# Eight PSUM banks for the edge network, look-ups in earlier stages, and a third output buffer in the row pass

## The edit

In the edge network each product gets a pair of banks of its own (psD, psS, psM, psZ, eight in all), a chunk passes through four turns (turned, mixed, deep, late) where it passed through three, the source tiles have six buffers and are loaded three turns ahead, and the normalization reads PSUM without a copy `z`. Of the look-ups, 20 go into the softmax, 144 into the attention sum and 36 stay in the edge network. In the attention sum GpSimd no longer adds the bias `b_p` to `x`: TensorE adds it as a product with a row of ones. The row pass has three buffers of output rows.

```diff
-FOUND_EARLY = 100
+FOUND_SOFT, FOUND_SUM, FOUND_TURN = 20, 144, 2
 SRC_BUFS = 6
+OUT_BUFS = 3
...
# row pass
-            if u > 1 and n == 0:
-                dve.wait_ge(s["stored_out"][b], 16 * (u // 2))
+            if u >= OUT_BUFS and n == 0:
+                dve.wait_ge(s["stored_out"][u % OUT_BUFS], 16 * (u // OUT_BUFS))
...
# softmax0
+        @block.gpsimd
+        def _(pool):
+            for n in range(FOUND_SOFT):
+                find_places(pool, k, n).then_inc(s["found"], 16)
+            pool.wait_ge(s["found"], 16 * FOUND_SOFT)
...
# attention0_sum, GpSimd
-                        pool.tensor_tensor(biased[:, j], x[:, j], c["b_p"][:].unsqueeze(1).to_broadcast([D, T, D]), ALU.add).then_inc(s["biased_ready"], 1)
-                for n in islice(places, FOUND_EARLY // pairs):
-                    find_places(pool, k, n).then_inc(s["found"], 16)
...
+            for n in range(FOUND_SOFT, FOUND_SOFT + FOUND_SUM):
+                find_places(pool, k, n).then_inc(s["found"], 16)
+            pool.wait_ge(s["found"], 16 * FOUND_SUM)
# attention0_sum, TensorE
-                        pe.wait_ge(s["biased_ready"], back.at(b))
-                        pe.matmul(psA[b][:], c["identity"][:], flat(biased, j), start=True, stop=False, skip_group_check=True)
+                        pe.wait_ge(s["loaded_x"][j], 16 * uses(back))
+                        pe.matmul(psA[b][:], c["identity"][:], flat(x, j), start=True, stop=False, skip_group_check=True)
+                        pe.matmul(psA[b][:], c["ones"][0:1, :], c["b_p"][0:1, :].unsqueeze(1).to_broadcast([1, T, D]), start=False, stop=False, skip_group_check=True)
...
# edge_mlp
-        psX, psY = bank("psX"), bank("psY")
+        psD, psS, psM, psZ = bank("psD"), bank("psS"), bank("psM"), bank("psZ")
...
+            for t in range(pairs + 3):
+                turn(*(pair(t + ahead) for ahead in (3, 2, 1, 0, -1, -2, -3)))
...
# edge_mlp, GpSimd
-                for n in islice(places, 9):
+                for n in islice(places, FOUND_TURN):
                     find_places(pool, k, n).then_inc(s["found"], 16)
...
# edge_mlp, TensorE: psS <- src, psD <- dst, psM <- Wb, Wa, psZ <- W1, then identity and hidden_out
+                        pe.wait_ge(s["rst_ready"], deep.at(b))
+                        wait_count(pe, s["x2_ready"], deep.n(b) - 1)
+                        pe.matmul(psZ[b][:], c["L1_gnn_W1"][:], rst[:, b], start=True, stop=True).then_inc(s["hidden_ready"], 1)
...
# edge_mlp, ScalarE
-                        act.activation(flat(z, b), psY[b][:], ACT.Copy).then_inc(s["z_kept"], 1)
...
-                    act.activation(square[:], z[:], ACT.Square).then_inc(s["square_ready"], 1)
+                        act.activation(flat(square, b), psZ[b][:], ACT.Square).then_inc(s["square_ready"], 1)
...
# edge_mlp, VectorE, in order: size(late), dstheld(turned, 0), r and x2(late), dstheld(turned, 1), neigh and rst(mixed)
-                dve.tensor_tensor(x2[:, at:at + 2], z[:], r[:].unsqueeze(3).to_broadcast([D, 2, T, D]), ALU.mult).then_inc(s["x2_ready"], 1)
+                    dve.tensor_tensor(x2[:, late.buf(b)], psZ[b][:].rearrange("p (t f) -> p t f", t=T),
+                                      r[:, b].unsqueeze(2).to_broadcast([D, T, D]), ALU.mult).then_inc(s["x2_ready"], 1)
```

More of the change, by code:

```diff
@@ L679, in __init__ @@
         self.x2 = sb("x2", [D, 2, UT, D])
-        self.x, self.u, self.t, self.x1, self.out = (sb(n, [P, 2, UT, D]) for n in ("x", "u", "t", "x1", "out"))
+        self.x, self.u, self.t, self.x1 = (sb(n, [P, 2, UT, D]) for n in ("x", "u", "t", "x1"))
+        self.out = sb("out", [P, OUT_BUFS, UT, D])
         self.square = sb("square", [P, 2, UT, D])
@@ L730, in store @@
             sp.wait_ge(s["out_ready"], 3 * (u + 1))
-            sp.dma_start(self.rows_of(k.s[3], k.out, u), self.out[0:self.height(u), u % 2]).then_inc(s["stored_out"][u % 2], 16)
+            sp.dma_start(self.rows_of(k.s[3], k.out, u), self.out[0:self.height(u), u % OUT_BUFS]).then_inc(s["stored_out"][u % OUT_BUFS], 16)
     def store_first(self, sp, u):
@@ L983, in dve_out @@
             dve.wait_ge(s[f"full{n}_ready"], u + 1)
-            if u > 1 and n == 0:
-                dve.wait_ge(s["stored_out"][b], 16 * (u // 2))
+            if u >= OUT_BUFS and n == 0:
+                dve.wait_ge(s["stored_out"][u % OUT_BUFS], 16 * (u // OUT_BUFS))
             gain = m["gain"][0:P, b, lo:hi].unsqueeze(2).to_broadcast([P, hi - lo, D])
-            dve.tensor_tensor(self.out[0:P, b, lo:hi], self.bank(u, n)[:, :, 0:D], gain, ALU.mult).then_inc(s["out_ready"], 1)
+            dve.tensor_tensor(self.out[0:P, u % OUT_BUFS, lo:hi], self.bank(u, n)[:, :, 0:D], gain, ALU.mult).then_inc(s["out_ready"], 1)
 def row_pass(k):
     nc = k.nc
-    with stage(nc, "rows", ["index"] + RowPass.SINGLE, RowPass.PAIRED) as s, ExitStack() as ctx:
+    with stage(nc, "rows", ["index"] + RowPass.SINGLE, RowPass.PAIRED, OUT_BUFS) as s, ExitStack() as ctx:
         rows = RowPass(k, s, ctx, "rows")
@@ L1020, in _ @@
             for b in (0, 1):
-                sp.wait_ge(s["stored_out"][b], 16 * ((rows.units + 1 - b) // 2))
                 sp.wait_ge(s["stored_x1"][b], 16 * ((rows.sources + 1 - b) // 2))
@@ L1025, in _ @@
                 sp.wait_ge(s["stored_d0"][b], 16 * per_end // 2)
+            for b in range(OUT_BUFS):
+                sp.wait_ge(s["stored_out"][b], 16 * ((rows.units + OUT_BUFS - 1 - b) // OUT_BUFS))
         @block.gpsimd
@@ L1102, in softmax0 @@
     R, PR = k.tiles, k.tiles // 2
-    single = ["row_flags", "row_flags_turned", "row_flags_kept", "scores_turned", "scores_kept", "cleared", "maximum", "shifted", "clipped", "exp_ready",
+    single = ["found", "row_flags", "row_flags_turned", "row_flags_kept", "scores_turned", "scores_kept", "cleared", "maximum", "shifted", "clipped", "exp_ready",
               "total_less", "total", "bounded", "root", "inverse", "alpha_ready", "first_ready", "columns_turned"] + Segments.SINGLE
@@ L1209, in attention0_sum @@
     pairs = k.pairs
-    single = ["start", "found", "weighted_ready", "rowsT_ready", "sum_ready", "biased_ready", "agg_ready", "t_ready", "stats_ready",
+    single = ["start", "found", "weighted_ready", "rowsT_ready", "sum_ready", "agg_ready", "t_ready", "stats_ready",
               "joined", "squared", "variance", "root", "inverse", "masked", "shift_ready", "x1_ready"]
@@ L1217, in bank @@
             return [ctx.enter_context(nc.psum_tensor(f"b0_{name}{b}", [D, CH], F32)) for b in (0, 1)]
-        src, weighted, x, biased, t_, x1 = (sb(n, [D, BUFS, T, D]) for n in ("src", "weighted", "x", "biased", "t", "x1"))
+        src, weighted, x, t_, x1 = (sb(n, [D, BUFS, T, D]) for n in ("src", "weighted", "x", "t", "x1"))
         agg = sb("agg", [D, BUFS, CH])
@@ L1293, in _ @@
         def _(pool):
[L1294 to L1301, removed]
-                        pool.tensor_tensor(biased[:, j], x[:, j], c["b_p"][:].unsqueeze(1).to_broadcast([D, T, D]), ALU.add).then_inc(s["biased_ready"], 1)
-                for n in islice(places, FOUND_EARLY // pairs):
-                    find_places(pool, k, n).then_inc(s["found"], 16)
-            unrolled_turns(pairs, turn)
-            pool.wait_ge(s["found"], 16 * FOUND_EARLY)
+            for n in range(FOUND_SOFT, FOUND_SOFT + FOUND_SUM):
+                find_places(pool, k, n).then_inc(s["found"], 16)
+            pool.wait_ge(s["found"], 16 * FOUND_SUM)
         @block.tensor
@@ L1357, in turn @@
                         dve.wait_ge(s["agg_ready"], back.at(b))
+                        dve.wait_ge(s["loaded_x"][j], 16 * uses(back))
                         wait_count(dve, s["x1_ready"], back.before().at(b))
@@ L1391, in edge_mlp @@
     pairs = k.pairs
-    single = ["start", "found", "weight", "bounded", "degree_root", "out_norm", "both_norms", "dstT_ready", "srcT_ready", "srcT_kept", "dstheld_ready", "biased_ready", "message_ready", "relu_ready", "sum_ready",
-              "rst_ready", "hidden_ready", "hT_ready", "z_ready", "z_kept", "square_ready", "size_ready", "root_ready", "inverse_ready", "x2_ready"]
-    with stage(nc, "l1", single, ["loaded_s", "loaded_d", "gathered", "stored"], BUFS) as s, ExitStack() as ctx:
+    single = ["start", "found", "weight", "bounded", "degree_root", "out_norm", "both_norms", "dstT_ready", "srcT_ready", "srcT_kept", "dstheld_ready", "biased_ready",
+              "message_ready", "relu_ready", "sum_ready", "rst_ready", "hidden_ready", "hT_ready", "z_ready", "square_ready", "size_ready", "root_ready",
+              "inverse_ready", "x2_ready"]
+    with stage(nc, "l1", single, ["loaded_s", "loaded_d", "gathered", "stored"], SRC_BUFS) as s, ExitStack() as ctx:
         def sb(name, shape, dt=F32):
@@ L1399, in bank @@
             return [ctx.enter_context(nc.psum_tensor(f"l1_{name}{b}", [D, CH], F32)) for b in (0, 1)]
[L1400 to L1403, removed]
+        src = sb("src", [D, SRC_BUFS, T, D])
```

(228 more changed lines are left out.)

## What the kernel has to compute

```python
# layer 0, attention: alpha is a softmax over the edges of a destination
agg = segment_sum(v[src] * alpha[:, None], dst, num_segments=N)
x = layernorm(x + relu(agg @ Wp.T + bp + x))
# layer 1, edge network
m = relu(concatenate([x[src], x[dst]], axis=1) @ W_edge + b_edge)
neigh = segment_sum(m, dst, num_segments=N)
rst = (1.0 + eps[0]) * x + neigh
x = layernorm(x + relu(rst @ W1 + b1) @ W2 + b2)
```

## Where the time went without the edit

| | before |
|---|---|
| time, median of 3 (lowest to highest) | 3620.49 us (3616.8 to 3627.56) |
| profiled execution: own time / span | 3623.26 / 3621.5 us |
| mean granted TensorE clock | 0.79 of full |
| busy TensorE / VectorE / ScalarE / GpSimd | 79% / 64% / 51% / 48% |
| row pass | about 30 to 1260 us |
| attention sum | about 1630 to 1826 us |
| edge network | about 1834 to 2345 us |

### One profiled run, no edit

How to read it: one execution, slowest core, us unless ns; L and a number is a source line. 1 busy time by engine, 2 the same in 40 slices (tenths; PEclk the granted TensorE clock), 3 DMA queues, 4 the chain that set the end, 5 groups by cost and what they waited for, 6 DMA issues and landing times. The chain is left out here.

```text
span 3621.5 us, 51612 instructions
## 1 busy us (share of the span) xinstructions
PE 2864.0 (79%) x13792; PEld 2015.1 (56%) x13793; DVE 2332.1 (64%) x6646; ACT 1854.4 (51%) x6285; POOL 1723.7 (48%) x1658
## 2 busy tenths in 40 slices
PE   4999999999999888847745578688868869963894
PEld 3766666767666555525433345454545559952552
DVE  5877777777788699978933455433367720047884
ACT  4888888888888600007732344322235533311875
POOL 2444444444400000008867765377677747730776
PEclk9999999999999899978978888856555557665555
DMA  3444454444567544427732233255466646522441
GB/s 104 165 165 163 163 162 160 167 162 164 172 205 214 173 126 129 129 66 208 203 88 70 76 95 107 85 148 166 132 185 191 192 122 169 157 65 58 152 145 61
DMA packets 774958, 512.90 MB, mean 142 GB/s; under 512 B 53273, under 2 KB 732674, under 8 KB 774597
## 3 DMA queue, kind: packets, MB, share of 16 engines
q1 hardware_dynamic: 716294, 447.18, 40.1%
q0 software_dynamic: 51200, 49.58, 5.7%
q10 hardware_dynamic: 7200, 13.14, 1.1%
HBM read 355.40 MB, written 196.98 MB: 153 GB/s over the span
## 5 line engine op out<-in xcount | busy, mean ns | idle before, releaser
L862 PE MATMUL rows_psO<-row_out,rows_x1T 128*125 128x130 f32 (+1 forms) x2000 | 415.7, 292 | 27.2 <-DVE rows_out L987 26.5
L863 PE MATMUL rows_psO<-hidden_out,rows_hT 128*125 128x130 f32 (+1 forms) x2000 | 409.0, 288 | 0.0
L862 PEld LDWEIGHTS rows_psO<-row_out,rows_x1T 128*125 128x125 f32 (+1 forms) x2000 | 333.9, 203 | 101.2 <-issue 99.8
L1040 POOL DMA_INDIRECT rows_ends<-in_x,src_ix x200 | 214.8, 1074 | 297.2 <-DMA s<-rows_ends 216.9
L1040 POOL DMA_INDIRECT rows_ends<-in_x,dst_ix x200 | 211.4, 1057 | 264.5 <-DMA d<-rows_ends 204.7
L863 PEld LDWEIGHTS rows_psO<-hidden_out,rows_hT 128*125 128x125 f32 (+1 forms) x2000 | 323.8, 202 | 0.0
L1695 ACT ACTIVATE conv_weighted<-conv_src,edge_scale 128x128 f32<-128x128 f32 x400 | 127.6, 389 | 350.8 <-DMA conv_src<-d,found 205.8
L845 PE MATMUL rows_psT<-rows_x1T,hidden_in 128*128 128x500 f32 (+1 forms) x500 | 277.2, 637 | 26.8 <-ACT rows_x1T L839 26.3
L2197 POOL DMA_INDIRECT out<-b_out,out_ix x200 | 200.2, 1001 | 185.2 <-ACT b_out L2186 126.1
L874 ACT ACTIVATE rows_square<-rows_psO 125x128 f32<-125x128 f32 (+1 forms) x1000 | 260.3, 279 | 53.9 <-PE rows_psO L863 53.6
L1718 PEld LDWEIGHTS conv_psA<-c_L_gnn_W,conv_agg 128*128 128x128 f32 x800 | 171.2, 316 | 183.7 <-DVE conv_agg L1783 112.3
(11 more groups left out here) (352 smaller groups left out, 7263.3 us busy)
## 6 DMA issues: line engine op xcount, KB each, us to landing
rows_x<-in_x SPq DMA_DIRECT2D x100, 500.0 KB
out<-rows_out SPq DMA_DIRECT2D x100, 500.0 KB
s<-rows_x SPq DMA_DIRECT2D x50, 512.0 KB, 3.9
b_x<-d SPq DMA_DIRECT2D x100, 256.0 KB
conv_src<-s SPq DMA_DIRECT2D x100, 256.0 KB, 3.1
h_dst<-in_dst_ext ACTq DMA_DIRECT2D x50, 256.5 KB
s<-rows_ends SPq DMA_DIRECT2D x50, 256.0 KB, 8.6
d<-rows_ends SPq DMA_DIRECT2D x50, 256.0 KB, 8.5
```

Source lines behind the costliest of these rows:

```text
L862: pe.matmul(self.tile(u, t), self.x1T[:, b, h, at:at + P], self.k.row_out[:], start=(t == lo), stop=False, skip_group_check=True)
L863: last = pe.matmul(self.tile(u, t), self.hT[:, b, h, at:at + P], self.k.hidden_out[:], start=False, stop=(t == hi - 1), skip_group_check=True)
L1040: pool.indirect_dma_start(out=ends[:, b, t], out_offset=None, in_=k.args["x"], in_offset=bass.IndirectOffsetOnAxis(ap=ix[:, n * T + t:n * ...
```

## Measured

New time over old: 0.963, so faster.

The changed kernel took 3480.18 us (median of four, 3478.97 to 3493.52) against 3618.64 us before on the same chip: ratio 0.963, 95% interval 0.959 to 0.966. That lies in the forecast range of 3395 to 3510 us, 37 us above the sum of 3443 us. The profiled execution had a span of 3491.7 us, 130 us less than the one shown before; it is the slowest of the four.

The account below looks back on a forecast made before the run. The prediction took TensorE, at about 345 us, to bound the new edge network, and TensorE to be busy for most of the row pass. 3620 - 155 - 7 - 15 = 3443 us; it predicted 3445 us, range 3395 to 3510.

Parts of the forecast that it names:

- GpSimd bounds the first part of the old stage, the chain through two pairs of banks the second: Edge network before: GpSimd busy 226.56 of 296 us up to 2130 us; then gathers alone, no engine full, bank pairs chaining engines.
- The new stage takes 355 us, set by TensorE at 345 us, while GpSimd's 236 issues need 307 us: Edge network after: 355 us with filling and draining against about 510 before, minus 155 us; TensorE about 345, GpSimd 307 us.
- The attention sum gains 7 us, GpSimd's 144 look-ups being its length: Attention sum: 144 look-ups at 1.3 us make 187 us against 194; no more than some 7 us comes back.
- The 20 look-ups in the softmax cost nothing: Softmax: the 20 look-ups fit into its 40 us, where GpSimd is idle, so no change in time.
- The third output buffer gives 15 us: Row pass: a third buffer of output rows gives back perhaps 15 us, with 26.5 us of waits reaching TensorE.
- It would be slower if TensorE's clock fell to 0.5: Edge network: at clock 0.5 TensorE needs 541 us plus filling, the whole kernel about 3660 us; chance of slower 0.03.

## Review

### Why the prediction was right in its direction and too large in its sum

The measured 3480 us lies in the range of 3395 to 3510 us and 37 us above the sum of 3443 us. The main cause of the measured 138 us is the edge network: from 510 to 371 us in the traces. Two limits stood one behind the other in it, and the change takes both. GpSimd had 300 indirect DMAs to issue there and now has 236. With the new edge network (eight banks, a fourth turn, more source buffers, no copy `z`) but with the 64 look-ups put back, the stage took 456 us; with the look-ups moved but the old edge network with its two pairs of banks it took 433 us. So the new edge network alone is worth 54 us of the stage and the moved look-ups alone 77 us; both at once gave 139 us, some 8 more than the two added. How the 54 us divide among the banks, the turn, the buffers and the missing copy is not shown.

Point by point:

- *GpSimd bounds the first part of the old stage, the chain through two pairs of banks the second.* Right in its outline: moving the look-ups alone gave 77 us, and the whole stage then ran at 17.3 us a turn, near the 17.7 us that the kernel before kept once only gathers were left. Replacing the chain alone gave 54 us. That the banks are what chains the engines is argued from the waits, as the other parts of the new edge network came with them.
- *The new stage takes 355 us, set by TensorE at 345 us, while GpSimd's 236 issues need 307 us.* The direction was right; the bound was named wrongly and the stage took 371 us. GpSimd sets it: 329.8 us of issues, each 0.3 us behind the last, with 3.5 us ahead of them and 37 us of draining through the last turns. Putting 64 issues back lengthened the stage by 85.4 us, as much as GpSimd's own time grew (85.1 us). TensorE is busy only 291 of 369 us. The 307 us were 236 times 1.3 us, priced from the median look-up (997 ns); the mean issue cost 1.40 us, because gathers averaged 1.11 us with some up to 2 us. The kernel before already showed a mean of 1067 ns for gathers. The forecast's 345 us of TensorE and some 10 us of filling and draining met 330 us of issues and 41 us of filling and draining: that the total came within 16 us is in part luck, as the bound was the wrong one and too long, the filling too short.
- *The attention sum gains 7 us, GpSimd's 144 look-ups being its length.* The size was right (6.3 us), by luck, as the reason was wrong. With 80 look-ups instead of 144 the stage stayed at 200.5 us (the 144 do fill 193 us of it now, so there is no room for more). What is left of the change in this stage is that TensorE no longer waits for GpSimd's bias sum (28.5 us before), and in exchange does the sum itself, 182 us busy instead of 142; no run moved the bias sum alone. Whether TensorE, VectorE (161 of 190 us) or their hand-offs set it now was not tried. The Trainium skill ("Trainium Kernel Development and Optimization", Performance Expectations) calls matmul busy time a bad metric for how close a kernel is to roofline. The trace agrees in that matmul busy rose by 40 us while weight loads stayed at 99 us and the stage got shorter.
- *The 20 look-ups in the softmax cost nothing.* Missed: 4.4 us. They begin 8.5 us into the stage, take 27.6 us and end after VectorE's last copy; the next stage begins 4.1 us later, as GpSimd has to wait for the last one to land. The softmax took 40.0 to 40.2 us in the three kernels with these look-ups and 35.8 us in the two without.
- *The third output buffer gives 15 us.* Mis-sized: 4.3 us when done alone (1 to 12 us). In the four kernels that have the buffer, VectorE's 80 us of waiting for stores turned into 84 to 98 us of waiting for loads, and TensorE's wait for its banks stayed between 20 and 32 us, against 26.5 us before. The last output rows of the row pass came at 1250.1, 1255.7, 1255.9 and 1263.6 us in these four profiled executions and at 1255.9 us before. That scatter is wider than the 4.3 us, so the 8 us that the profiled execution of the changed kernel lost there need no cause in the change.
- *It would be slower if TensorE's clock fell to 0.5.* The granted clock rose instead, from 0.82 over the stage to 0.90, and to 1.00, the upper of its two levels, in the 100 us near the end where TensorE waits only 7 us for gathered rows. In the kernel with the look-ups put back it was 0.71 while TensorE was busy 54% of the time and 1.00 later, at 92%. This case's 3660 us also allows some 31 us of filling beside the 541 us of TensorE, where the forecast allowed 10.

Of the 37 us by which the measured time exceeds the sum, 16 are the edge stage, some 11 the third buffer and 4 the softmax; the other 6 lie within the spread of executions (the changed kernel's four span 15 us).

### What to carry to other kernels

Price a serial queue by the mean cost of an issue with its gap, not by the median, and add filling and draining of the pipeline: both are in the trace of the kernel before. GpSimd was busy 325.6 us with 300 issues in the old stage, with 0.30 us between two, so 236 of them come to 327 us; the first gather began 5 us into that stage and the last ended 40 us before the next. That estimate gives 372 us, and the new stage took 371. Moving work off a busy queue pays only up to the next limit in that stage, so find that one first; here the moved look-ups alone leave the stage 63 us longer than both together, the new edge network alone 85 us. Before adding a buffer to end a wait, ask what the engine will wait for next: here 80 us of VectorE's waiting for stores became 84 us of waiting for loads, and the kernel gained 4.3 us.

### What the runs showed of the hardware

An indirect DMA of 128 rows kept GpSimd busy 1.00 us at the median whether its rows held 16 bytes (the look-ups) or 512 (the gathers), with 0.30 us to the next one; some took up to 2.0 us. The Trainium skill ("DMA: Bandwidth & Descriptors", SWDGE vs HWDGE vs iDMA) says that descriptors of DMAs issued from GpSimd are computed in software on that engine. The trace agrees in that every issue occupies GpSimd, for the same time at both sizes; what GpSimd computes in that time it can't show.
